# Decoder layers on eight cores: the first rows by a second queue, one-column products on VectorE, a residual added earlier, and a new hand-written order

## The edit

- The first of the six `rows` transfers (half 0 of chunk 0) is issued by ScalarE's queue ahead of its other work, while SyncE issues x. SyncE's list is the same without it.
- fuse:0 makes A0 and qk_bias alone. A new fill, fuse:3, makes a row for qb: bk_s, repeated over 128 columns, times Wq_c gives Wq_c' bk_s on every partition (qb_row), and the constant qb_bias as before. ScalarE copies it out.
- qb is no fill any more. VectorE multiplies xn by qb_row and reduces it, once for each pair, and then scales as before.
- In layer 1 avg takes the sum times 1/total plus xn in one instruction; the transpose of that is copied by ScalarE.
- GpSimd clears `ones` first, then `minus_half`; the fillers wait for one semaphore count instead of two.
- The list is written anew. Of filler products there are 23 instead of 28. Layer 0's down:0,0 and innerd:0,0 are split by pair, other gate products of both layers change between inner and innerd, and one flip and one turn go to VectorE while another turn goes to ScalarE.

```diff
-    stats:0,0 stats:0,1 warm:0,12 norm:0,1 norm:0,0 flip:0,1,0 fuse:0 xnT:0,1 xnT:0,0 rows flipd:0,0,1 flipd:0,0,0
-    qk:0 qb flip:0,1,1 qk:1 flipd:0,0,2 flip:0,1,2 score:0,0,0 max:0,0,0 score:0,0,1 score:0,0,2 kc max:0,0,2
-    max:0,0,1 top:0,0 qs fuse:1 s2 exp:0,0,1 vc exp:0,0,0 score:0,1,1 max:0,1,1 exp:0,0,2 score:0,1,0 max:0,1,0
-    score:0,1,2 turn:0,0,1 turn:0,0,0 max:0,1,2 s2exp top:0,1 exp:0,1,2 turnd:0,0,2 sum:0,0,1 exp:0,1,0 sum:0,0,0
-    sum:0,0,2 exp:0,1,1 p2 turn:0,1,0 s2mix avg:0,0 on:0,0 turn:0,1,1 s2c gate:0 turnd:0,1,2 c2s:0 mix:0 sum:0,1,1
-    sum:0,1,0 sum:0,1,2 warm:1,2 stats:1,0 on:0,1 avg:0,1 norm:1,0 xnT:1,0 gate:1 c2s:1 tile:0,8,0 mix:1 stats:1,1
-    warm:2,2 hu:0,8,0 norm:1,1 tile:0,5,0 tile:0,0,0 hu:0,5,0 hu:0,0,0 tile:0,9,0 warm:5,3 xnT:1,1 lg:0 fuse:2
-    tile:0,9,1 hu:0,9,0 tile:0,1,0 softmax:0 rank:0 tile:0,6 hu:0,9,1 tile:0,3 gates:0 hu:0,6 down:0,9,1 tile:0,4
-    hu:0,1,0 gt:0 tile:0,2 hu:0,3 inner:0,1,0 hu:0,4 hu:0,2 tile:0,7 innerd:0,4 inner:0,6 tile:0,0,1 hu:0,7 innerd:0,3
...
-    hu:0,8,1 hu:0,5,1 yT:0,0 stats:2,0 hu:0,1,1 innerd:0,1,1 norm:2,0 down:0,8,1 innerd:0,5,1 warm:4,4 down:0,2,1
-    anyrow down:0,7,1 y:0,1 down:0,1,1 xnT:2,0 down:0,5,1 qw:0 yT:0,1 stats:2,1 max:1,0,1 score:1,0,1 norm:2,1
...
+    stats:0,1 warm:0,11 stats:0,0 norm:0,0 fuse:0 warm:6,3 norm:0,1 flipd:0,1,0 flipd:0,0,1 xnT:0,0 fuse:3 flipd:0,0,0
+    flip:0,1,1 xnT:0,1 qk:0 flipd:0,0,2 qb flip:0,1,2 max:0,0,2 max:0,0,1 max:0,0,0 score:0,0,0 score:0,0,2 rows
+    score:0,0,1 kc fuse:1 top:0,0 qs exp:0,0,0 exp:0,0,2 vc qk:1 s2 max:0,1,1 max:0,1,0 exp:0,0,1 score:0,1,1
+    score:0,1,0 max:0,1,2 score:0,1,2 s2exp turn:0,0,1 turnd:0,0,2 turn:0,0,0 sum:0,0,1 sum:0,0,2 exp:0,1,1 top:0,1
+    exp:0,1,0 s2mix sum:0,0,0 exp:0,1,2 p2 on:0,0 turn:0,1,0 avg:0,0 s2c turn:0,1,1 gate:0 c2s:0 turn:0,1,2 mix:0
+    sum:0,1,0 sum:0,1,1 stats:1,0 sum:0,1,2 on:0,1 avg:0,1 xnT:1,0 norm:1,0 gate:1 c2s:1 mix:1 stats:1,1 fuse:2
+    hu:0,9,0 warm:1,2 tile:0,9,0 tile:0,0,0 tile:0,5,0 norm:1,1 hu:0,8,0 tile:0,8,0 hu:0,0,0 warm:3,2 xnT:1,1 lg:0
+    hu:0,5,0 softmax:0 tile:0,7 tile:0,3 tile:0,1,0 tile:0,6 rank:0 gates:0 hu:0,7 tile:0,2 gt:0 tile:0,0,1 hu:0,3
+    inner:0,6 tile:0,4 hu:0,1,0 hu:0,6 hu:0,2 hu:0,0,1 inner:0,2,0 innerd:0,5,0 hu:0,4 inner:0,2,1 innerd:0,3 down:0,6
+    innerd:0,4 down:0,9,0 down:0,5,0 inner:0,1,0 innerd:0,0,0 innerd:0,7 down:0,3 down:0,2,0 down:0,4 tile:0,1,1
+    inner:0,5,1 down:0,8,0 down:0,7,0 down:0,0,0 y:0,0 down:0,1,0 tile:0,5,1 down:0,7,1 inner:0,1,1 any hu:0,1,1
+    hu:0,5,1 yT:0,0 stats:2,0 hu:0,9,1 innerd:0,0,1 norm:2,0 hu:0,8,1 tile:0,9,1 anyrow tile:0,8,1 down:0,1,1
+    down:0,2,1 y:0,1 down:0,5,1 down:0,0,1 xnT:2,0 down:0,9,1 penalty down:0,8,1 qw:0 yT:0,1 score:1,0,0 stats:2,1
...
+        def load_rows(queue, s, c, *half):
+            some = slice(4 * D * c, 4 * D * (c + 1))
+            for half in half or range(2):
+                first = BR * (2 * s + half) - SHIFT[s]
+                queue.dma_start(rows[:, s, half].rearrange("p j e -> p (j e)")[:, some],
+                                rows_dram[first:first + 128, some]).then_inc(rows_loaded[s][half][c], 16)
...
-            load_rows(0, 0)
-            load_rows(0, 1)
+            load_rows(sp, 0, 0, 1)
+            load_rows(sp, 0, 1)
...
+            load_rows(act, 0, 0, 0)
...
-                        pe.wait_ge(bqk_done, 1)
-                        pe.wait_ge(zeroed, 2)
-                        mm = products_of(name, [(0, D, W["Wqc"], W["Wks"]), (D, 1, W["Wks"], W["bq_c"]),
-                                                (D + 1, 1, ones[:, :], bqk[:, :]), (D + 2, 1, W["Wqc"], W["bk_s"])])
+                        mm = products_of(name, [(0, D, W["Wqc"], W["Wks"]), (D, 1, W["Wks"], W["bq_c"])])
+                    elif at == [3]:
+                        pe.wait_ge(first_in, 16)
+                        pe.wait_ge(bqk_done, 1)
+                        pe.wait_ge(zeroed, 1)
+                        mm = products_of(name, [(0, D, W["bk_s"].to_broadcast([128, 128]), W["Wqc"]), (D, 1, ones[:, :], bqk[:, :])])
...
-                    wait_filled(name)
-                    dve.tensor_scalar(minus_qb[:, :], ring(name)[:, 0:PAIRS], qb_bias, -SCALE, ALU.add, ALU.mult
-                                      ).then_inc(emptied(name), 1)
+                    await_copy(dve, "fuse3")
+                    dve.wait_ge(xn_done, max(due("norm", 0, s) for s in range(PAIRS)))
+                    for s in range(PAIRS):
+                        ins = dve.tensor_tensor_reduce(qb_terms[:, s, :], xn[:, s, :], qb_row, 1.0, 0.0, ALU.mult,
+                                                       ALU.add, minus_qb[:, s:s + 1])
+                    step(ins)
+                    step(dve.tensor_scalar(minus_qb[:, :], minus_qb[:, :], qb_bias, -SCALE, ALU.add, ALU.mult))
...
-                    dve.tensor_scalar(on[:, s, :], ps[:, SUM_BANKS[s], 0:D], rtotal[:, s:s + 1], None, ALU.mult
-                                      ).then_inc(on_done, 1)
+                    if layer:
+                        average = dve.scalar_tensor_tensor(out=on[:, s, :], in0=sums, scalar=rtotal[:, s:s + 1],
+                                                           in1=xn[:, s, :], op0=ALU.mult, op1=ALU.add)
...
-                    dve.tensor_tensor(onT[:, cs], ring(name)[:, 0:PAIR], xnT[:, cs], ALU.add
-                                      ).then_inc(emptied(name), 1)
```

More of the change, by code:

```diff
@@ L80 @@
[L80 to L84, removed]
@@ new lines @@
+    hu:0,5,1 yT:0,0 stats:2,0 hu:0,9,1 innerd:0,0,1 norm:2,0 hu:0,8,1 tile:0,9,1 anyrow tile:0,8,1 down:0,1,1
+    down:0,2,1 y:0,1 down:0,5,1 down:0,0,1 xnT:2,0 down:0,9,1 penalty down:0,8,1 qw:0 yT:0,1 score:1,0,0 stats:2,1
+    max:1,0,0 score:1,0,2 norm:2,1 score:1,0,1 max:1,0,2 max:1,0,1 xnT:2,1 top:1,0 qw:1 exp:1,0,2 score:1,1,2
+    max:1,1,2 score:1,1,0 max:1,1,0 exp:1,0,0 score:1,1,1 exp:1,0,1 turnd:1,0,2 turn:1,0,0 turn:1,0,1 sum:1,0,2
+    max:1,1,1 sum:1,0,0 sum:1,0,1 exp:1,1,0 top:1,1 exp:1,1,2 avg:1,0 turnd:1,1,2 exp:1,1,1 on:1,0 turn:1,1,0
@@ new lines @@
+    turnd:1,1,1 o1:0 sum:1,1,2 sum:1,1,1 stats:3,0 norm:3,0 sum:1,1,0 on:1,1 xnT:3,0 warm:2,2 avg:1,1 o1:1 tile:1,7,0
+    tile:1,11,0 stats:3,1 tile:1,2,0 hu:1,7,0 norm:3,1 tile:1,9,0 hu:1,11,0 xnT:3,1 tile:1,13,0 hu:1,2,0 hu:1,9,0 lg:1
+    tile:1,0 tile:1,9,1 hu:1,13,0 softmax:1 rank:1 hu:1,0 hu:1,9,1 tile:1,8 tile:1,2,1 hu:1,8 hu:1,3 tile:1,3 hu:1,2,1
+    tile:1,1 tile:1,5 tile:1,7,1 gates:1 hu:1,1 hu:1,5 tile:1,11,1 hu:1,7,1 tile:1,4 hu:1,11,1 gt:1 hu:1,4 tile:1,12
+    tile:1,6 hu:1,12 innerd:1,2 inner:1,5 hu:1,6 innerd:1,8 tile:1,10 hu:1,10 down:1,2 inner:1,7 inner:1,6 inner:1,1
@@ L89 @@
+    inner:1,12,0 down:1,5 innerd:1,0 innerd:1,4 tile:1,13,1 innerd:1,9 innerd:1,10 down:1,0 innerd:1,11 down:1,7
+    down:1,9,0 down:1,6 down:1,1 hu:1,13,1 inner:1,12,1 innerd:1,13 down:1,10 innerd:1,3 down:1,8 down:1,4 down:1,3
+    down:1,12,0 down:1,11 down:1,13 down:1,9,1 y:1,1 down:1,12,1 yT:1,0 yT:1,1 warm:5,3 y:1,0
 """
@@ L105, in fill_of @@
 def fill_of(kind, *at):
-    if kind in ("warm", "fuse", "any", "qs", "kc", "qk", "vc", "s2", "p2", "s2c", "score", "turn", "turnd", "flip", "flipd", "qb",
+    if kind in ("warm", "fuse", "any", "qs", "kc", "qk", "vc", "s2", "p2", "s2c", "score", "turn", "turnd", "flip", "flipd",
                 "on", "gate", "c2s", "qw", "o1", "xnT", "lg", "gt", "yT", "tile", "inner", "innerd"):
@@ L392, in _ @@
         def _(sp):
[L393 to L404, removed]
             sp.dma_start(x_in[:, :, :], d["x"]).then_inc(x_loaded, 16)
             sp.dma_start(first_w[:, :], d["first_w"]).then_inc(first_in, 16)
[L408 to L410 removed]
+            load_rows(sp, 0, 0, 1)
+            load_rows(sp, 0, 1)
+            load_rows(sp, 0, 2)
             sp.dma_start(second_w[:, 0:n_second], d["second_w"]).then_inc(second_in, 16)
             sp.dma_start(selT[:, :], d["selT"]).then_inc(sel_loaded, 16)
[L413 to L415 removed]
+            load_cols(sp, 1, 0)
+            load_cols(sp, 1, 1)
+            load_cols(sp, 1, 2)
             sp.dma_start(third_w[:, :], d["third_w"]).then_inc(third_in, 16)
             sp.dma_start(up[0][:, :, :], d["up0"]).then_inc(up_in[0], 16)
[L418 to L420 removed]
+            load_rows(sp, 1, 0)
+            load_rows(sp, 1, 1)
+            load_rows(sp, 1, 2)
             sp.dma_start(mask_u8[:, :], d["mask"]).then_inc(mask_in, 16)
@@ L434, in _ @@
         def _(pool):
-            for tile, value in [(minus_half[:, :], -0.5), (ones[:, :], 1.0), (masked[:, :], MASKED),
+            for tile, value in [(ones[:, :], 1.0), (minus_half[:, :], -0.5), (masked[:, :], MASKED),
                                 (zeros[:, :], 0.0), (p2[:, :, :], 0.0), (gates3[:, :, :], 0.0)]:
@@ L603, in _ @@
                     products_of(name, [(0, PAIR, A0, xnT[:, columns(span(s))])]).then_inc(ring_filled, 1)
-                elif kind == "qb":
-                    await_ring(pe, name, copied=["xnT0,0", "xnT0,1", "fuse0"])
```

(6 more changed lines are left out.)

38 lines of the change are left out of this document (14 added, 24 removed).

## What the kernel has to compute

```
x = x + xattn0(layernorm(x), ctx)     # attention both ways, a sigmoid gate between the two results
x = x + ffn0(layernorm(x))            # 8 experts of 128, top 2, and a shared one of 256
x = x + xattn1(ctx, ctx, layernorm(x), wi, mask)   # attention over ctx, masked
x = x + ffn1(layernorm(x))            # 8 experts of 176, top 2, a shared one of 352 with a gate

xattn0: Q = a Wq_c' + bq_c;  K = c Wk_s' + bk_s;  V = c Wv_s' + bv_s
        char2sub = softmax(Q K' / sqrt(128)) V
        sub2char = the same from ctx to x, read at 56 interpolated places
        gate = sigmoid([char2sub, sub2char] Wg' + bg)
        out = gate * char2sub + (1 - gate) * sub2char
```

## The kernel as it stood

| | us |
|---|---|
| median of the runs shown (99.4 and 109.09) | 104.25 |
| profiled execution, whole | 98.54 |
| its span on the slowest core, core 0 | 96.5 |
| spans of cores 1 to 7 | 94.7 to 95.7 |
| TensorE busy | 89.6 (93% of the span) |
| VectorE, ScalarE, GpSimd busy | 57.9, 40.0, 12.4 |

### Profiler output for the unedited kernel

How to read it: one execution, slowest core, us unless ns; L and a number is a source line. 1 busy time by engine, 2 the same in 40 slices (tenths; PEclk the granted TensorE clock), 3 DMA queues, 4 the chain that set the end, 5 groups by cost and what they waited for, 6 DMA issues and landing times.

```text
span 96.5 us, 2030 instructions; the slowest of 8 cores (94.7 to 96.5 us)
## 1 busy us (share of the span) xinstructions
PE 89.6 (93%) x692; PEld 74.3 (77%) x692; DVE 57.9 (60%) x212; ACT 40.0 (41%) x106; POOL 12.4 (13%) x34
## 2 busy tenths in 40 slices
PE   5959999999999997899999996999979899999993
PEld 5949926729999895798899632298969699988972
DVE  0521936698848377945886687571745889577221
ACT  5004212917760342724742106958403486455110
POOL 7220000200000120001400220000020200027600
PEclk9999999999999999759999999999999999999999
DMA  2799989999999999810000000000000000000001
GB/s 64 122 346 302 264 297 303 297 363 323 353 324 335 329 334 252 263 48 0 7 0 3 0 0 0 0 10 0 0 0 7 0 0 0 0 0 0 7 0 54
DMA packets 4537, 12.08 MB, mean 125 GB/s; under 512 B 464, under 2 KB 2000, under 8 KB 4272
## 3 DMA queue, kind: packets, MB, share of 16 engines
q1 hardware_dynamic: 4528, 11.95, 40.1%
HBM read 11.82 MB, written 0.13 MB: 124 GB/s over the span
## 4 chain that ended last, share of the span: by engine, by line
PE 79%; DVE 7%; DMA 5%; issue 3%; SPq 1%; POOL 1%; ACT 1%; DVEq 0%; ACTq 0%
PE ps L519 19%; PE ps L475 12%; PE ps L508 12%; PE ps L490 9%; PE ps L541 9%; PE ps L481 9%; DMA rows<-in_ctx 5%; PE ps L551 3%; PE ps L681 2%; DVE prob L898 2%; POOL rstd L451 1%; DVE xn L819 1%; DVE stats L808 1%; DVE qk L1062 1%; DVE x L794 1%
## 5 line engine op out<-in xcount | busy, mean ns | idle before, releaser
L519 PE MATMUL ps<-xnT,up 128*128 128x112 f32 (+2 forms) x136 | 23.5, 321 | 0.5 <-DVE hu L1030 0.5
L519 PEld LDWEIGHTS ps<-xnT,up 128*128 128x128 f32 (+1 forms) x136 | 20.7, 198 | 1.1 <-issue 0.7
L541 PE MATMUL ps<-hu,down 128*128 128x112 f32 (+2 forms) x64 | 12.7, 327 | 0.0
L490 PE MATMUL ps<-cols,qk 128*64 128x500 f32 x48 | 10.9, 590 | 0.5 <-DVE qk L1062 0.4
L508 PE MATMUL ps<-rows,pT 125*64 125x128 f32 (+1 forms) x192 | 11.4, 275 | 0.0
L758 ACT ACTIVATE sg<-ps 128x224 f32<-128x224 f32 (+2 forms) x25 | 7.6, 316 | 8.6 <-PE ps L519 7.7
L1030 DVE SCALAR_TENSOR_TENSOR hu<-sg,ps 128x112 f32<-128x112 f32 (+2 forms) x34 | 9.9, 313 | 1.9 <-ACT sg L758 1.5
L508 PEld LDWEIGHTS ps<-rows,pT 125*64 125x64 f32 (+1 forms) x192 | 10.4, 137 | 0.6 <-issue 0.4
L541 PEld LDWEIGHTS ps<-hu,down 128*128 128x128 f32 (+1 forms) x64 | 10.2, 195 | 0.8
L551 PE MATMUL ps<-ones 128*128 128x128 f32 x56 | 9.8, 333 | 1.0 <-POOL masked L437 1.0
L551 PEld LDWEIGHTS ps<-ones 128*128 128x128 f32 x56 | 8.9, 243 | 1.2 <-POOL masked L437 1.0
(11 more groups left out here) (143 smaller groups left out, 117.2 us busy)
## 6 DMA issues: line engine op xcount, KB each, us to landing
rows<-in_ctx SPq DMA_DIRECT2D x12, 256.0 KB, 10.7
up<-in_up SPq DMA_DIRECT2D x1, 1760.0 KB, 18.3
cols<-in_ctxT SPq DMA_DIRECT2D x3, 500.0 KB, 11.6
up<-in_up SPq DMA_DIRECT2D x1, 1280.0 KB, 15.9
down<-in_down SPq DMA_DIRECT2D x1, 896.0 KB, 19.5
second_w<-in_second_w SPq DMA_DIRECT2D x1, 770.0 KB, 9.8
down<-in_down SPq DMA_DIRECT2D x1, 640.0 KB, 16.0
spread<-in_spread SPq DMA_DIRECT2D x1, 336.0 KB, 19.1
```

The costliest lines, as they stand in the source:

```text
L490: mm = pe.matmul(ring(name)[HALF * half:HALF * half + HALF, 0:CHUNK], qk[:, s * PAIR + HALF * half:s * PAIR + HALF * half + HALF], cols[:, ...
L519: mm = pe.matmul(ring(name)[0:M, part * n:part * n + n], up[layer][:, part, t * 128:t * 128 + M], xs, start=True, stop=True)
L541: mm = pe.matmul(ps[:, SUM_BANKS[b], real_columns(sl)], down[layer][0:M, t, :], hu[0:M, t, real_columns(sl)], start=first, stop=last)
```

## Timing with the edit

Faster: a run takes 2.1% less time than it did.

The new kernel's median is 96.97 us (96.67 to 108.82, 11 runs) against 100.78 (99.0 to 109.09, 10 runs) for the one before on the same chips. The ratio is 0.9788, its 95% interval 0.9731 to 0.9845. So 96.97 / 0.9788 = 99.1 us, what stands on its other side, is before at its best (99.0, 99.1 and 99.4 of the ten); most of its others took 100.5 to 101.2. The gain is clear of noise, about 2.1 us against before's best and 3.7 against its usual; by the interval it isn't settled on which side of 2% the ratio lies. The profiled execution took 96.91 us, of which the slowest core's span is 95.0. The forecast was 97.0.

The account below looks back on a forecast made before the run. TensorE's waits, full stretches and clock bound it. Start (-0.54 or -0.26), layer 0's experts (-1.0), layer 1 (+0.2) and 2.04 around the span gave core 0 97.2, core 2 96.7; middle 97.0 us, range 95.0 to 101.5.

Parts of the forecast that it names:

- What bounds the kernel: Whole kernel: TensorE's waits and full stretches; time is the scores' begin plus 83.0, 1.5 if the clock falls, and 2.04.
- Rows 0.75 earlier, first scores -1.33 or -0.75: Start: rows by ScalarE's queue land 0.75 us earlier; first scores come 1.33 earlier on core 0, 0.75 on core 2.
- The low bound: Start: the least shift of the rows if only the DMA issue is saved, 0.47 us.
- x late, at no cost: Start: x shares the engines with the rows and may land 0.4 to 0.8 us later, costed at nothing.
- qk:1 +0.22: Behind the first scores: qk:1, formerly ahead of them, now stands behind vc, costing 0.22 us.
- kc late by +0.3: Behind the first scores on core 0: kc waits for the second block's weights, costing 0.3 us; none on core 2.
- on:0,0 +0.27: Right behind p2: on:0,0, with no turn between, waits for the sum's scaling on VectorE, costing 0.27 us.
- Start in all: Start, gains less what is given back behind the scores: -0.54 us on core 0, -0.26 on core 2.
- qb 1.0 us on VectorE, hidden: Start: qb's passes take VectorE 1.0 us (bounds 0.6 and 1.7), covered by 2.3 us before the second scores.
- Layer 0's experts -1.0: Router's product to yT:0,0: fewer tiles and down products, less a bank wait of 0.35; -1.0 us (bounds -1.4 and -0.4).
- Layer 1 +0.2: Layer 1: down products ahead of qw:0 cost 0.1 us, a half tile behind xnT:3,1 another 0.1.
- Rival 3, the clock: Whole kernel: fewer fillers bring more clock falls, 1.5 us each; two more on one core give 100.0 us; chance 0.16.

Follow-up runs that it names:

- The new front: The changed kernel's list up to lg:0; with all the new code and before's list from there, 99.71 us, ratio 1.0056.
- the old rest: Before's list from lg:0; here with before's list ahead of it too, fuse:3 ahead of qb, in the new code: 98.55 us, ratio 0.9878.
- the old front: New code, before's list up to lg:0 and fuse:2, fuse:3 ahead of qb, the changed kernel's list from there: 97.28 us, ratio 0.9782.
- the filled front: Before's list up to lg:0, the changed kernel's from there, new code, with 16 instead of 12 filler products at the start: 96.71 us, again 96.69.

## Afterwards

### Why the prediction's total held and its sum did not

- **What bounds the kernel**: right in that a microsecond counts where TensorE waits, and that the 1.5 us beyond are the clock. The step "the time is the scores' begin plus 83.0 plus 1.5 or so if the clock falls" also stands. What failed was to take the clock as a thing that the change leaves alone in the likeliest case, with core 0's fall kept in its 97.2 and absent from core 2's 96.7. The falls went from 176 of 474 cores to 1 of 94, and that is most of the gain: 0.4 us are the cores' clean spans (95.06 to 94.68), and the falls are the rest, some 1.7 of the 2.1 us against before's best executions and some 3.3 of the 3.7 against its usual ones.
- **Rows 0.75 earlier, first scores -1.33 or -0.75**: the step that failed. The last rows came 0.11 earlier, the first scores 0.38. By elimination most of the 0.38 is the passes taken out: the code with the old list has -0.43 (0.20 of it behind the first flips), and undoing the second queue gives back only 0.10. The hole at 3.5 did fill, but what was moved there was taken from x, the first weights and the next rows. The low bound, the issue time of 0.47, was no bound either. The Trainium skill ("DMA: Bandwidth & Descriptors", section "Issuing engines are not separate DMA queues") says that transfers of all issuing engines run on the same DMA engines. The trace agrees: x lands at 4.33 beside the rows against 3.04 without. Of the issue time that, by the same section of the Trainium skill, a second issuer saves, nothing is seen behind them: the last rows land at 10.93 with the second queue and at 10.91 without.
- **x late, at no cost**: estimated 0.4 to 0.8, measured 1.2. It was hidden all the same.
- **qk:1 +0.22**: the stretch from first scores to p2 grew by 0.16. **kc late by +0.3** on core 0: not there, as the scores didn't come early enough for it.
- **on:0,0 +0.27**: its idle is 0.16, the stretch grew by 0.37. Start in all: -0.54 or -0.26 predicted; at lg:0 it is 37.20 to 37.40, **+0.20**. The new front is slower than the old one with the same code (37.40 against 36.92 at lg:0).
- **qb 1.0 us on VectorE, hidden**: 0.8, hidden, 1.16 us to spare.
- **Layer 0's experts -1.0**: the bank wait behind gt:0 is there, ahead of inner:0,6, 0.28 where 0.35 was taken; the stage gave -0.71 (lg:0 to yT:0,0), on core 0 against core 5 of before -0.79 from the first tile behind the wait. Within the bounds, the term was 0.2 to 0.3 too large. The half tiles behind yT:0,0 were free, as said: 2.56 before, 2.57 after.
- **Layer 1 +0.2**: xnT:2,0 to yT:1,1 is 39.72 before and 39.73 after. The scaling with xn added takes 0.35, as the one without did.
- **Rival 3, the clock**: the mechanism was named and its sign was wrong. It counted fillers (10 fewer instructions); what mattered is where they stand: without the six between fuse:0 and the first flips 15 of 46 cores fell. Before could also lose its clock at the router (two of its 16 traced cores did). After's idle there is 0.45 and 0.54 us, no less than before's 0.40 and 0.53, and why it cost no fall in the traced cores isn't shown. Nor is the new rest's share told apart: with the same front, the old rest had 24 falls in 96 cores and the new one 5 in 48, on different chips.

So 97.0 was met by luck. The gain forecast for a core was 1.06 (core 2) to 1.34 us (core 0); the runs showed 0.45. By that, core 2's 95.7 gives 95.2, and 97.3 with the 2.04 around it, while the 1.6 us of core 0 vanish with its fall. Two things made up for the 0.6 us too much: the middle kept half of the difference between core 0 and core 2 (0.25), and the base, core 2's 95.7, was 0.6 over the mean of its seven (95.06), where the slowest core of after is 0.4 over its own.

### What to carry to other kernels

Read the granted clock of every core of several executions, not of one: the time of eight cores is the slowest one's, and a fall that a core has once in three to five executions is in nearly every execution of the eight. Judge a reordering by two numbers, the clean span and the count of cores that fell: here -0.4 us came from the first and the rest, 1.7 to 3.3 us, from the second. TensorE's idle times say where to look for falls and where a filler may pay, but they don't predict the count. A transfer moved to a second queue is to be followed by its arrivals, and those of its neighbours, before anything is subtracted.

### What the runs showed of the hardware

- A granted clock of 0.50 (1.2 GHz) came in stretches of 3.41 or 6.83 us, in the traces always at or behind an idle of TensorE at one of two places, in a kernel otherwise busy. With only the router's idle changed, 50 of 96 cores fell with 1.53 us in three pieces, 10 of 44 with 1.08, none of 48 with 0.61. With only the start changed, 15 of 46 fell without the six fillers and 1 of 94 with them, 5 of 48 with the old front and none of 96 with eight more passes. It isn't idle alone: rows by SyncE left 1.82, 1.63 and 1.63 us on three cores ahead of the first flips, and one core of the filled front had 1.58, and no core of these kernels fell. What tells these apart stays open.
- A short stretch costs a core of before 1.8 us in the mean (96.83 against 95.06), a long one 3.6 (98.67). In the traces it begins between just ahead of the idle's end and 1.7 us behind it.
- On core 0 the DMA engines moved 381 GB/s at 3.5 us when a second engine had issued a transfer at 0.7, where they had moved nothing; and then 121 GB/s at 4.5 instead of 295. The pause moved, and what it is isn't known.
- A multiply and reduce of 128 elements takes VectorE 0.28 us and 0.08 for the read of its result, no more than the plain pass over 128 (0.29).
